# Spare identity products on TensorE in seven places of a two-layer transformer kernel

### Which function is being tuned?

```python
# 1: cosine attention, 16 heads, DK = 64, DV = 128
queries, keys, values = l2norm(...), l2norm(...), l2norm(...)
attn = square(relu(1 - r * (1 - queries @ keys.T)))
out = (tanh_norm(attn @ values) * tanh(silu(gates)) * exp(ls_hws)) @ Wo
# 2: gated MLP, inner width 1408, 4-bit weights, RMS norm
# 3: causal softmax attention, 32 query heads in 8 groups, head width 16
scores = einsum('bqgjd,bkgd->bgjqk', q, k) / 4          # masked above the diagonal
ctx = einsum('bgjqk,bkgd->bqgjd', softmax(scores), v);  y = ctx @ Wo.T
# 4: gated MLP, inner width 1408, ternary weights
```

### What does the change do?

A new function, `stir`, multiplies the 128x128 float32 identity by itself into a PSUM tile that is not in use at that point, and nothing reads the result. It is called in TensorE's program at these places: before the first head (6, 6 and 12 products, the first 6 in the second batch only); in the opening turn of the second attention, after `pass1` in the steps 6 to 23 (2 to 5 products in each, by the width of the scores, 75 in all); in the last turn, one in each step from 3 to 23, and 4 behind it; in the output projection, 2 behind each tile's transposes; and 30 at the end of the first batch. In the last turn one wait on VectorE's maxima comes ahead of the first product.

```diff
--- before.py
+++ after.py
@@ -136,6 +136,12 @@
     def body(self, base):
 
         self.base, self.count = base, 0
+
+
+def stir(pe, out, ident, n):
+
+    for _ in range(n):
+        pe.matmul(out, ident[:], ident[:], start=True, stop=True)
 
 
 def rsqrt(link, dve, y, x, tmp):
@@ -740,9 +746,12 @@
                 pe.wait_ge(enter.s_xt_lo, j + 1)
                 project(0, j, 0)
         else:
+            stir(pe, agg_ps[:, 0, :], ident, 6)
             for j in range(NT):
                 project(0, j, 0)
+        stir(pe, agg_ps[:, 0, :], ident, 6)
         transposes_qk(0, 0, NT)
+        stir(pe, agg_ps[:, 0, :], ident, 12)
         transposes_qk(0, 1, NT + 3)
         pe.wait_ge(s_free, PREP + 2)
         similar(0, 0, 0)
@@ -1713,6 +1722,12 @@
                     pass2(g, n)
                 if g + 1 < G1 and (g >= 0 or n >= EARLY):
                     pass1(g + 1, n // NP1, n % NP1)
+                if g < 0 and n >= EARLY + 2:
+                    stir(pe, sum_ps[:, 0:P], ident, P1[n % NP1][3] // P + 1)
+                if g + 1 == G1 and n == 3:
+                    pe.wait_ge(s_max, 2 * NP1 * PAIR * G1 + BANKS)
+                if g + 1 == G1 and n >= 3:
+                    stir(pe, p1_ps[0][:, 0:P], ident, 1)
                 if g >= 0:
                     for s in weigh_at(n):
                         weigh(g, s)
@@ -1735,6 +1750,7 @@
         for n in range(3):
             for s in weigh_at(n + STEPS):
                 weigh(G1 - 1, s)
+        stir(pe, p1_ps[0][:, 0:P], ident, 4)
         for x in TAIL:
             fill(x)
 
@@ -1962,6 +1978,7 @@
 
         for t in range(NT):
             ctx_transposes(t)
+            stir(pe, self.y_ps[-1][:, 0:P], self.K["ident"], 2)
         for t in range(NT):
             product(t)
         for t in range(NT // 2):
@@ -2271,6 +2288,8 @@
                         out1.tensor(pe)
                         gu.tensor(pe, begun=2)
                         down.tensor(pe)
+                        if enter:
+                            stir(pe, tr_ps[0][:, 0:P], K["ident"], 30)
 
                     @block.scalar
                     def _(act):
```

### What does the profiler show before the change?

One profiled execution on the slowest core, in us unless ns is written; L12 is line 12 of the kernel. 1 busy time (PEld: TensorE's weight loads), 2 busy tenths in 40 slices (PEclk: granted clock), 3 DMA queues, 4 the chain that ended last, 5 costly groups with the idle time before them and its releaser, 6 DMA issues. The chain is left out here.

```text
span 3264.5 us, 52288 instructions
## 1 busy us (share of the span) xinstructions
PE 3086.6 (95%) x18912; PEld 2496.1 (76%) x18912; DVE 2135.1 (65%) x5253; ACT 1571.9 (48%) x2551; POOL 76.1 (2%) x156
## 2 busy tenths in 40 slices
PE   6999999999998999989979999999999989999899
PEld 6999999987777444368879999999878764443687
DVE  5777777776765677454647777777766656773535
ACT  4555555553232576633335555555532325765322
POOL 0000000000001011000000000000000010110000
PEclk9999999999998699889989999999999986998899
DMA  1000000012420000032100000000124200000321
GB/s 55 20 20 19 19 19 19 20 49 62 115 81 20 1 1 1 1 120 76 61 26 20 20 19 19 19 19 20 51 68 117 71 20 1 1 2 1 104 68 55
DMA packets 119020, 122.66 MB, mean 38 GB/s; under 512 B 24640, under 2 KB 82752, under 8 KB 118848
## 3 DMA queue, kind: packets, MB, share of 16 engines
q1 hardware_dynamic: 118848, 120.39, 12.4%
HBM read 103.59 MB, written 16.78 MB: 37 GB/s over the span
## 5 line engine op out<-in xcount | busy, mean ns | idle before, releaser
L664 PE MATMUL heads0b_fill<-heads0b_w,xT_hi 128*128 128x384 f32 x1024 | 266.4, 341 | 11.7 <-DVE heads0b_w L938 11.7
L664 PE MATMUL heads0a_fill<-heads0a_w,xT_hi 128*128 128x384 f32 x1024 | 265.7, 340 | 1.0 <-DVE xT_lo L300 1.0
L703 PEld LDWEIGHTS heads0b_agg_ps<-heads0b_vn,heads0b_attn 128*128 128x128 f32 x2048 | 244.8, 193 | 14.8 <-DVE heads0b_attn L981 5.3
L703 PE MATMUL heads0b_agg_ps<-heads0b_vn,heads0b_attn 128*128 128x128 f32 x2048 | 251.1, 277 | 5.2 <-DVE heads0b_attn L981 2.9
L703 PEld LDWEIGHTS heads0a_agg_ps<-heads0a_vn,heads0a_attn 128*128 128x128 f32 x2048 | 244.2, 192 | 14.9 <-DVE heads0a_attn L981 5.3
L703 PE MATMUL heads0a_agg_ps<-heads0a_vn,heads0a_attn 128*128 128x128 f32 x2048 | 250.3, 277 | 5.2 <-DVE heads0a_attn L981 2.9
L981 DVE TENSOR_TENSOR heads0b_attn<-heads0b_aff 128x1024 f32<-128x1024 f32 x128 | 156.7, 1224 | 112.7 <-PE heads0b_agg_ps L703 67.9
L981 DVE TENSOR_TENSOR heads0a_attn<-heads0a_aff 128x1024 f32<-128x1024 f32 x128 | 156.8, 1225 | 111.6 <-PE heads0a_agg_ps L703 68.0
L664 PEld LDWEIGHTS heads0b_fill<-heads0b_w,xT_hi 128*128 128x128 f32 x1024 | 185.1, 190 | 13.5 <-DVE heads0b_w L938 12.1
L664 PEld LDWEIGHTS heads0a_fill<-heads0a_w,xT_hi 128*128 128x128 f32 x1024 | 184.2, 190 | 3.0 <-DVE xT_lo L300 1.2
L664 PE MATMUL heads0b_fill<-heads0b_w,xT_lo 128*128 128x384 f32 x512 | 172.8, 337 | 0.0
(11 more groups left out here) (536 smaller groups left out, 7408.3 us busy)
## 6 DMA issues: line engine op xcount, KB each, us to landing
heads0a_w_raw<-in_Wkv SPq DMA_DIRECT2D x15, 384.0 KB, 4.1
heads0b_w_raw<-in_Wkv SPq DMA_DIRECT2D x15, 384.0 KB, 4.0
gu0a_raw_gu<-in_gu_words SPq DMA_DIRECT2D x11, 512.0 KB, 4.9
gu0b_raw_gu<-in_gu_words SPq DMA_DIRECT2D x11, 512.0 KB, 4.7
out0a_wo_raw<-in_Wo SPq DMA_DIRECT2D x16, 256.0 KB, 4.1
out0b_wo_raw<-in_Wo SPq DMA_DIRECT2D x16, 256.0 KB, 4.1
heads0a_w_raw<-in_Wqg SPq DMA_DIRECT2D x15, 256.0 KB, 3.5
heads0b_w_raw<-in_Wqg SPq DMA_DIRECT2D x15, 256.0 KB, 3.4
```

Of the source, the lines that this page charges most:

```text
L664: mm = pe.matmul(out, xT[x][:, k, j * P:(j + 1) * P], w[y][:, k, :], start=(k == 0 and (x, y) == PAIRS[0]), stop=(k == KD - 1 and (x, y) = ...
L703: mm = pe.matmul(agg_ps[:, t, :], attn[j % 2][:, t * P:(t + 1) * P], vn[e][:, j, :], start=(j == 0 and t % HALF == 0), stop=(j == NT - 1), ...
```

### What were the times without the change?

| | |
|---|---|
| median of three runs | 3265.46 us (3264.46 to 3265.52) |
| the profiled execution | 3266.48 us, its span 3264.5 us |
| TensorE busy (matmul) | 3086.6 us, 95% |
| TensorE busy (weight load) | 2496.1 us, 76% |
| VectorE busy | 2135.1 us, 65% |
| ScalarE busy | 1571.9 us, 48% |
| granted clock of TensorE, mean | 0.948 |

### What was expected?

TensorE was taken to be on the path where the change acts, for long stretches at half speed. Gains of 20 us (last turn), 8 (opening with turn 0) and 10 (elsewhere) sum to 38, taken as 31: 3234 us, between 3208 and 3262.

### What happened to the run time?

The kernel needs nearly the same time, 0.19% less.

| | before | after |
|---|---|---|
| median of 20 runs | 3264.99 us | 3259.52 us |
| lowest and highest | 3257.86 to 3268.84 us | 3244.02 to 3269.08 us |
| ratio, 95% interval | | 0.9981 (0.9972 to 0.9990) |
| span of the profiled execution | 3264.5 us | 3263.3 us |
| granted clock, mean | 0.948 | 0.973 |

The changed kernel is 0.19% faster, some 5 to 6 us. Half of the lost clock is back, and little of the time. The changed kernel also varies more. Its 20 runs follow their mean clock: 3244.02 us at 0.982, 3259.99 us at 0.973, 3269.08 us at 0.970.

What follows compares the result with a forecast made beforehand.

Steps and rivals of the forecast that it cites:

- The opening with turn 0: Second attention's opening turn and turn 0: 4 us lost, 8 us given back, net 4 us gained, 8 in both batches.
- The last turn: Second attention's last turn: some 36 us at about 0.57 shrinks towards ScalarE's 18 us; 10 us saved, 20 in both batches.
- The opening: Second attention's opening turn, set by VectorE: 75 products fill TensorE's halved load and some more; 4 us lost.
- Turn 0: Second attention's turn 0: some 30 us at half clock with two thirds of the steady rate gives back 8 us.
- The first heads, the batch border and the output projection: Low-clock stretches there, such as 12 us at 0.58: about 2 us gained in each of five places, 10 in all.
- the prediction's rival: Opening's clock stays at half; both batches lose 33 us, less 15 us gained elsewhere: 3316 us; chance of slower 0.09.

### Why was the prediction right in its direction and wrong in its size?

The prediction was 3234 us, a gain of 31 us, with 3208 to 3262 us as its range. The kernel took 3259.5 us against 3265.0 us: inside the range near its end, with a sixth of the gain. The opening with turn 0 missed by most: forecast to win 8 us in both batches together, it lost some 7 to 10 us. The last turn won 12.3 us where 20 were forecast, and the other places about 2 us where 10 were forecast.

**The main cause.** The products in the opening turn of the second attention cost nearly what the products in its last turn win: they are some 20 us of TensorE in each batch, and the clock that they raised fell again behind them. Without the opening's products the changed kernel took 3250.2 us, 0.9960 of the kernel before (0.9947 to 0.9972), against 0.9981 with them. With the opening's products alone it took 3273.9 us, 1.0030 (1.0015 to 1.0045). With the last turn's products alone it took 3251.4 us, 0.9961 (0.9949 to 0.9974).

**The opening, said to lose 4 us in each batch.** The sign was right, and so was that the products take more of TensorE than the clock frees: 5.2 and 6.5 us were lost there. But the opening was not VectorE's alone to set, as the prediction had it. Before, in a stretch at 0.50, TensorE was busy for 10.34 us of 12 and VectorE for 9.31 us, and from 1056 us to the opening's end TensorE waited 2.6 us for VectorE and VectorE 4.8 us for TensorE: the two paced each other. With the products TensorE was busy for 12.00 us of 12 in the middle of the opening, at full clock, and from 1056 us on no wait of it is recorded, while VectorE waited 9.1 us for it. The 75 products, in 18 groups, are about 20 us of TensorE by an estimate from 0.42 us for the first of a group and 0.22 us for each further one. TensorE was busy for 47.84 us in place of 38.96 us, so the higher clock took only about 11 us off its other work.

**Turn 0, said to give back 8 us. This step failed.** It gave back 2.5 us in each batch. The size of 8 us was right for a turn at full clock: in the one traced batch where the clock stayed at 0.95 the turn took 35.8 us in place of 43.7 us. But the products end with the opening. In all six traced batches that had them the clock fell again in turn 0, in five of them for 20.5 to 27.3 us, in the changed kernel's first batch 8.5 us after the turn's start. Before, it had been low for the first 31 us of the turn. In three of the six it then fell for some 24 us in turn 1, which took 45.0 us. In eight batches without the opening's products turn 1 took 37.0 to 39.4 us, with one fall of 6.8 us or none. The prediction took a raised clock as handed on to the next turn. In all six the clock rose after the opening's first product and fell after its last one: in the changed kernel's first batch these products ran from 1049.1 to 1082.0 us, and the clock was full from 1057.4 to 1091.5 us. Why turn 0 itself, with TensorE busy, did not keep the clock is open. From the first scores to the end of turn 2 the six batches with products averaged 174.4 us and the eight without 167.0 us, so the place that was to win 4 us net lost 7.4 us in the traced executions, which were slower than the median ones. By the medians of all runs it lost 3.4 us a batch (0.9981 less 0.9960, of 3265 us) to 4.9 us (1.0030 less 1).

**The last turn, said to save 10 us in each batch. The clock came as forecast, the saving did not.** It saved 6.2 us: 33.96 us at a clock of 1.00 in place of 40.12 us at 0.64. The prediction let ScalarE set the pace at full clock, with the products partly in its waits. The trace shows TensorE busy for 33.20 of the 33.96 us and ScalarE for 22.54 us. A lone product holds its follower back by 0.42 us, not by the 0.245 us that the long chains of the first attention had given, so the 21 of the turn's steps take 8.8 us of TensorE. A second product in each step made the turn 2.25 us longer, half of the 4.6 us that these took, so such products lie on the path in part. How much of the 8.8 us did is open, since the one try with fewer products lost the clock: with a product in every second step alone the clock fell and the turn took 43.8 and 47.0 us, more than with none. Of the gain of the first batch some 2.5 us were lost again in the gate of the MLP behind it, 138.0 us long in place of 135.5 us; why is open.

**The first heads, the batch border and the output projection, said to give 2 us in each of five places.** This step failed too. They gave 0.9 us ahead of the first head of the first batch, 0.9 us at the border, 0.7 us and -0.4 us in the two output projections, 2 us in all. For the output projections even that is within the scatter: from the last exponential to the gate the traces with their products took 48.2 to 49.7 us and those without 47.7 to 49.3 us. Without the opening's products, the kernel with all of these and the one with the last turn's alone differ by 1.2 us (3250.2 and 3251.4 us), within the runs' spread. The low clock was there, but at the border TensorE waits for a chain of other engines: the first head's first product came 6.55 us behind the end of the last tile's output both before and after.

**What the prediction's rival said.** A clock that stays at half through the opening, with 3316 us, did not come: with the products the clock was at full speed for all but some 10 us of the opening (mean 0.90 in both batches).

The Trainium skill, page "TensorE: Matmul & The Clock Gate", section "What's actually happening", says that "the default state is throttled, and activity releases the throttle". The trace agrees on the two levels and on the rise in the opening. It shows besides that busy records don't tell which level is granted: turn 0 before had TensorE busy for 42.30 of 43.72 us at a mean clock of 0.64, turn 2 for 34.50 of 37.03 us at 1.00.

### What carries over to other kernels?

Repairing a low granted clock paid in the last turn, where TensorE was by far the busiest engine, and not in the opening, where it and VectorE paced each other and the products outweighed what the clock gave: look at the engine whose result ends the step, and at its busy share, before filling gaps. Whether fewer products in the opening, or more of them on into turn 0, would have paid was not run. Fill with products where they stay to the end of the stretch that needs the clock, since a clock raised ahead of it may fall again within it. Price a filler by its pitch in the place where it goes (here 0.42 us alone, 0.22 us in a group), and take the net of each place from a run that has this place alone, as a gain in one can hide a loss in another.

### What did the runs show of the hardware?

- Half of the fillers were worse than none: one product in each step held the last turn at a clock of 1.00 (33.96 us), one in every second step left it at 0.69 and 0.58 (43.8 and 47.0 us), none at 0.61 to 0.64 (40.1 to 40.7 us).
- A float32 product of 128 columns, two instructions, held the next work of another shape back by 0.42 us when alone and by 0.22 us for each further one behind it. The Trainium skill, page "TensorE: Matmul & The Clock Gate", section "Step-by-step: what each phase is for", says that loads of weights can be pulled ahead of matmuls in flight; a load that is hidden inside a group and not in front of a lone product would fit these two numbers, and no run here tested that.
- At full clock a steady turn took 37.03 us in every trace, within 0.04 us. A turn with one fall of 6.8 us took 39.3 to 39.5 us, and one with a fall of some 24 us took 45.0 us.
